# A two-layer state-space and mixture-of-experts kernel: softplus, tile transposes, pair sums and fillers are moved

**Profile.** The page is one execution under the profiler, slowest core; times in us unless marked ns, Lnnn a source line. Parts: engine busy times, 40 slices in busy tenths (PEclk is TensorE's granted clock), DMA queues, the critical chain, the costliest instruction groups (busy, mean ns, idle before and its releaser), DMA issues.

```text
span 156.9 us, 2124 instructions; the slowest of 8 cores (154.9 to 156.9 us)
## 1 busy us (share of the span) xinstructions
PE 135.6 (86%) x544; PEld 82.3 (52%) x544; DVE 127.4 (81%) x299; ACT 90.4 (58%) x205; POOL 81.0 (52%) x67
## 2 busy tenths in 40 slices
PE   6495667996698499759999999999999998999992
PEld 2263333432245254435556556556656744888892
DVE  0885999999997859999999999999973893678652
ACT  3248999889690125147668678677644431264540
POOL 3003157767684610504489989979978111036410
PEclk9958555899999999987999999999999999999999
DMA  5799999994000049972012023022022000000000
GB/s 144 167 309 335 330 282 323 325 337 182 0 0 0 0 159 299 326 257 96 2 67 71 4 67 67 0 67 67 4 67 67 2 0 0 0 4 2 0 0 33
DMA packets 7355, 17.50 MB, mean 112 GB/s; under 512 B 1072, under 2 KB 1840, under 8 KB 7344
## 3 DMA queue, kind: packets, MB, share of 16 engines
q1 hardware_dynamic: 7200, 17.24, 36.1%
q10 hardware_dynamic: 144, 0.13, 0.3%
HBM read 17.24 MB, written 0.13 MB: 111 GB/s over the span
## 4 chain that ended last, share of the span: by engine, by line
PE 66%; DVE 12%; ACT 7%; issue 5%; POOL 4%; DMA 4%; SPq 1%; DVEq 0%; POOLq 0%; ACTq 0%
PE ps_gu L1062 29%; PE ps_out L1092 16%; PE ps_out L982 4%; PE ps_t L1074 4%; DMA ctx_t<-ctx_in 4%; DVE state L1461 3%; POOL state L580 3%; PE ps_out L977 2%; ACT ps_decay L824 2%; PE ps_b L941 2%; PE ps_b L1062 2%; DVE cw L1416 1%; PE ps_b L957 1%; PE ps_out L968 1%; PE ps_x L924 1%
## 5 line engine op out<-in xcount | busy, mean ns | idle before, releaser
L1062 PE MATMUL ps_gu<-wide_raw,xn_next 128*128 128x512 f32 x88 | 43.3, 618 | 0.0
L644 POOL TENSOR_TENSOR wide_hl<-wide_raw,wide_hl 128x1024 fp32r<-128x1024 f32 x9 | 21.2, 2360 | 20.1 <-ACT wide_hl L723 20.1
L902 ACT ACTIVATE th<-ps_gu 128x256 f32<-128x256 f32 x29 | 11.1, 383 | 24.1 <-PE ps_gu L1062 24.1
L1062 PEld LDWEIGHTS ps_gu<-wide_raw,xn_next 128*128 128x128 f32 x88 | 16.3, 196 | 12.1 <-issue 11.6
L1092 PE MATMUL ps_out<-down_w,hid_t 128*128 128x256 f32 x88 | 22.5, 382 | 0.0
L580 POOL TENSOR_TENSOR state<-state,c_now 128x1024 f32<-128x1024 f32 (+1 forms) x9 | 17.9, 1995 | 7.9 <-DVE state L1461 7.9
L1473 DVE TENSOR_TENSOR_SCAN state<-ps_x,state 128x512 f32<-128x512 f32 x16 | 19.6, 1223 | 0.6
L1434 DVE SCALAR_TENSOR_TENSOR hid<-ps_gu,cw,th 128x128 f32<-128x128 f32 (+11 forms) x63 | 18.3, 335 | 0.9
L651 POOL TENSOR_TENSOR down_lo<-down_w,down_hi 128x512 fp32r<-128x512 f32 x9 | 11.5, 1282 | 13.0 <-ACT down_hi L723 13.0
L809 ACT ACTIVATE ps_x<-delta,a_neg 128x255 f32<-128x255 f32 x32 | 14.0, 473 | 5.3 <-DVE delta L1150 3.7
L1515 DVE SCALAR_TENSOR_TENSOR th<-th,ps_gu 128x256 f32<-128x256 f32 x29 | 11.9, 410 | 5.3 <-ACT th L902 5.1
(11 more groups left out here) (191 smaller groups left out, 240.7 us busy)
## 6 DMA issues: line engine op xcount, KB each, us to landing
wide_raw<-wide_in SPq DMA_DIRECT2D x20, 512.0 KB, 11.1
down_w<-down_in SPq DMA_DIRECT2D x20, 256.0 KB, 12.2
pack<-pack_in SPq DMA_DIRECT2D x2, 273.0 KB, 6.3
conv_w<-conv_in SPq DMA_DIRECT2D x2, 133.0 KB, 3.8
x<-x_in SPq DMA_DIRECT2D x1, 256.0 KB, 3.3
ctx_t<-ctx_in ACTq DMA_DIRECT2D x1, 129.5 KB, 2.8
ctx_t<-ctx_in SPq DMA_DIRECT2D x1, 129.5 KB, 5.5
out<-x_own SPq DMA_DIRECT2D x1, 128.0 KB, 1.9
```

The source lines that it names most:

```text
L644: nc.gpsimd.tensor_tensor(wide_hl[:, j, 0], wide_raw[:, j, 0], wide_hl[:, j, 1].bitcast(F32), ALU.subtract).then_inc(wide_lo_done, 1)
L1062: mm = pe.matmul(gu_bank(arg)[:], xn, w, start=(i == 0), stop=(i == len(prods) - 1))
```

**Starting point.**

| what | before |
|---|---|
| time, median of 3 runs | 158.94 us (158.75 to 159.88) |
| the profiled execution: its own time | 158.66 us |
| the profiled execution: span of the slowest core | 156.9 us |
| TensorE busy | 135.6 us (86%) |
| VectorE busy | 127.4 us (81%) |
| ScalarE busy | 90.4 us (58%) |
| GpSimd busy | 81.0 us (52%) |
| one copy of a weight half on ScalarE (L723, 128x1024) | 1052 ns |
| one subtraction of it on GpSimd (L644) | 2360 ns |

**Computes.**

```python
x = x + tanh(g_xattn[0]) * L0_xattn(ctx, layernorm(x))   # state-space layer, gated by silu(z)
x = x + tanh(g_ffn[0])   * L0_ffn(layernorm(x))          # 14 experts of 176, top 2, and a shared one of 352
x = x + tanh(g_xattn[1]) * L1_xattn(ctx, layernorm(x))
x = x + tanh(g_ffn[1])   * L1_ffn(layernorm(x))          # 16 experts of 128, top 2, and a shared one of 256

# in a state-space layer (B, C, dt are projections of u, u = silu(conv(in_proj(ctx))))
delta = softplus(dt_proj_w @ dt + dt_proj_b)
state = state * exp(delta * A) + (delta * u) * B         # step after step over 256 positions, 16 states
y = sum_n(state * C) + D * u;  y = y * silu(z)           # z = layernorm(x)
```

**Change tried.** Fillers: six in place of two between the two input projections, three in place of two after them. VectorE takes the statistics of x behind both convolutions and not ahead of them. VectorE adds the two halves of each pair of the last scan unit, and TensorE adds one product for each pair in place of two; the start of layer two's softplus goes between these additions. GpSimd's part of that softplus waits until the gating is done, and its end stands behind the split of B, ahead of the router's logits, and not in the third step of the FFN; `delta_u` goes from the fourth step to the third. In layer one's renormalisation tile 0 is normalised before tile 1's moments, and tile 1 is turned behind the first matmul of the first gate/up product. In layer two the picking of tile 0 goes behind the moments. The splitting of weights goes one step later (SPLIT_LAG).

```diff
-SPLIT_LAG, EARLY_DOWNS, DOWN_SLOTS = 2, 4, (7, 11, 15, 20)
+SPLIT_LAG, EARLY_DOWNS, DOWN_SLOTS = 3, 4, (7, 11, 15, 20)
             if y == 0 and k == 2:
-                o.append(("softplus_end", 1))
-            if y == 0 and k == 3:
                 o.append(("delta_u", 1))
...
                 elif what == "rest":
+                    pool.wait_ge(gated_done, NH)
                     softplus_rest(pool, nc.gpsimd, arg)
...
             in_proj(0)
-            keep_warm(ps_out[1], 2)
+            keep_warm(ps_out[1], 6)
             in_proj(1)
-            keep_warm(ps_out[1], 2)
+            keep_warm(ps_out[1], 3)
...
-                if g >= LAST_UNIT - 1:
-                    for h in (range(NH) if g < LAST_UNIT else reversed(range(NH))):
...
+                if g == LAST_UNIT:
+                    for n, h in enumerate(reversed(range(NH))):
+                        pe.wait_ge(pair_added, n + 1)
+                        mm = pe.matmul(ps_out[0][:, h * L:(h + 1) * L], ident, unit(g)[:, h, 0], start=False,
+                                       stop=(h == 0))
...
+            def turn_x(y, t):
+                pe.wait_ge(normed_done, NH * y + t + 1)
+                turn(turn_bank(t), [normed[:, t, d * P:(d + 1) * P] for d in range(NH)], xn_psum)
...
                 elif what == "turn_x":
-                    for t in range(TOKENS[arg]):
...
+                    turn_x(arg, 0)
...
                         mm = pe.matmul(gu_bank(arg)[:], xn, w, start=(i == 0), stop=(i == len(prods) - 1))
+                        if arg == i == 0:
+                            turn_x(0, 1)
...
             halve_conv(dve, nc.vector, 0)
+            conv(0)
+            silu_conv(0)
+            conv(1)
             dve.wait_ge(x_s, 16)
             for t in range(NH):
                 stats(Z_NORM[0] + t, x[:, t])
             for t in range(NH):
                 moments(Z_NORM[0] + t)
-            conv(0)
-            silu_conv(0)
-            conv(1)
...
             def late():
+                def add_pair(h):
+                    last = unit(LAST_UNIT)
+                    nc.vector.tensor_tensor(last[:, h, 0], last[:, h, 0], last[:, h, 1], ALU.add).then_inc(pair_added, 1)
+
+                dve.wait_ge(weighted_by_vector, 1)
+                add_pair(1)
+                softplus_start(1)
+                dve.wait_ge(weighted_by_pool, pool_weighted(LAST_UNIT))
+                add_pair(0)
...
-                softplus_start(1)
...
-                    if t:
-                        pick(0)
-                    moments(Z_NORM[1] + t, (lambda: shift(1, 0)) if t else None)
+                    moments(Z_NORM[1] + t)
+                pick(0)
+                shift(1, 0)
...
                     stats(X_NORM[y] + t, running(y, t))
+                    if t:
+                        normalise(X_NORM[y], normed[:, 0], running(y, 0)).then_inc(normed_done, 1)
                     moments(X_NORM[y] + t)
-                for t in ts:
-                    normalise(X_NORM[y] + t, normed[:, t], running(y, t)).then_inc(normed_done, 1)
+                last = len(ts) - 1
+                normalise(X_NORM[y] + last, normed[:, last], running(y, last)).then_inc(normed_done, 1)
...
                     else:
                         split_b(1, 2)
+                        softplus_part(1)
+                        softplus_end(1)
...
-                elif what == "softplus_end":
-                    softplus_part(1)
-                    softplus_end(1)
```

More of the change, by code:

```diff
@@ L408, in build @@
         summed = sem("summed")
+        pair_added = sem("pair_added")
         acc_done = sem("acc_done")
@@ L968, in add_up @@
                     pe.matmul(ps_out[0][:], ident, flat(skip[:, 0]), start=True, stop=False)
-                if g >= LAST_UNIT - 1:
-                    for h in (range(NH) if g < LAST_UNIT else reversed(range(NH))):
[L972 to L975, removed]
+                if g == LAST_UNIT:
[3 more added lines that the diff above has]
+                                       stop=(h == 0))
+                elif g == LAST_UNIT - 1:
+                    for h in range(NH):
+                        pe.wait_ge(weighted_by_pool, g + 1 + h)
                         for i in range(2):
                             mm = pe.matmul(ps_out[0][:, h * L:(h + 1) * L], ident, unit(g)[:, h, i], start=False,
-                                           stop=(g == LAST_UNIT and h == 0 and i == 1))
+                                           stop=False)
                 else:
@@ L1032, in _ @@
                 elif what == "turn_x":
-                    for t in range(TOKENS[arg]):
-                        pe.wait_ge(normed_done, NH * arg + t + 1)
-                        turn(turn_bank(t), [normed[:, t, d * P:(d + 1) * P] for d in range(NH)], xn_psum)
+                    turn_x(arg, 0)
                 elif what == "logits":
@@ L1176, in stats, with moments @@
                 nc.vector.bn_stats(stat[:, n], src).then_inc(stat_done, 1)
-            def moments(n, between=None):
+            def moments(n):
                 dve.wait_ge(stat_done, n + 1)
@@ L1182, in moments @@
                 nc.vector.bn_aggr(mv[:, n], stat[:, n]).then_inc(mv_done, 1)
-                if between:
-                    between()
                 dve.wait_ge(mv_done, n + 1)
```

**Outcome.** Faster: a run takes 1.1% less time than it did.

The kernel after takes 157.52 us (median of 8 runs, 157.41 to 158.11), the kernel before 159.41 us (8 runs, 158.63 to 160.13). The ratio is 0.989, with a 95% interval of 0.9858 to 0.9923: 1.1% faster, where 153.5 us were forecast.

What follows compares the result with a forecast made beforehand. TensorE, running products with hardly a gap from about 69 us to the first FFN's end, was taken as the bound there. Gains of 3.8 (FFN head) + 1.0 (start) + 0.6 (pair sums, transposes) = 5.4 us gave 153.5 us, range 152.0 to 155.6.

Steps and rivals of the forecast that it cites:

- The head of the first FFN: Before and at a gate/up product: ending layer two's delta ahead of the router frees decays and C's copy, gaining 3.8 us.
- the half-speed product: Gate/up product after TensorE's 2.60 us wait: 3.46 us where the same instructions take 1.94 us a step later, booked as gain.
- The rest of the first FFN: Slower case: nine weight copies of 1.05 us holding up TensorE lose 9.5 us, time 163 us; slower by over 1%: 0.03.
- The start: Input projections: four more fillers end x_proj about 1.5 us earlier, VectorE's later statistics give part back; 1.0 us gain.
- The half-speed projection: At the start, TensorE idles 2.04 us for the second context, then projects at half speed; with more fillers, full clock expected.
- Pair sums: Last scan unit: adding pairs on VectorE halves TensorE's additions, but VectorE adds itself and works beside GpSimd; 0.3 us gain.
- Tile 1's later transposes: Turning tile 1 later, with layer one's renormalisation, gains another 0.3 us.
- Layer two's normalisation: The second normalisation's new order was booked at 0.

**Why the prediction was wrong.**

The direction was right, the size was not: 5.4 us were forecast and 1.9 us measured (159.41 to 157.52 us, a ratio of 0.989, from 0.9858 to 0.9923), and the time lies 1.9 us above the upper end of the range, 155.6 us. The main cause of the outcome: two parts of the change, softplus ahead of the router and the later splitting of weights, gain 3.5 us at the head of the first FFN, the later splitting then costs 1.8 us over the rest of it, and the other parts gain and lose about the same. In the kernel before with just these two parts the time was 156.88 us against 158.65 us, a ratio of 0.988, as good as the whole change.

On the mean of the cores the kernel's last addition came 1.58 us earlier. From the router's logits to the tanh of the FFN's step 6 (of 22 steps, counted from 0) 3.97 us were gained, over steps 6 to 20 1.76 us lost, at the start 0.57 us lost, in layer two 0.18 us lost, and elsewhere 0.13 us gained.

**The head of the first FFN: near in size by luck, wrong in mechanism.** The forecast was 3.8 us: TensorE's wait of 2.60 us at its transposes, because ScalarE's copy of C waited for the softplus and the transposes for that copy, and 1.52 us for the gate/up product behind it, which ran at half speed, less 0.3 us. Measured from the router's logits to the tanh of step 6, the gain is 3.76 us on core 0 (18.79 to 15.03 us). But the softplus moved alone gave only 1.45 us of it. The copy of C came early and the transposes no longer waited, yet TensorE then stood 2.30 us at its next copy of B, which needs VectorE's first multiplications of layer two's scan. What bounds this stretch is VectorE's work from the logits to those multiplications. The softplus is 0.68 + 0.69 = 1.37 us of it; the other part is a stall of about 2 us that the prediction did not count. The router's weights, 28 columns, took 2.23 us on every core before, and 0.19 us after. They ended together with a GpSimd subtraction of 2.35 us that had started just ahead of them. Here are GpSimd's and VectorE's rows in the timeline of the kernel before (core 1):

```profile
62.46 2.35 POOL L644 TENSOR_TENSOR wide_hl<-wide_raw,wide_hl 128x1024 fp32r<-128x1024 f32 x1 [6.92 <-ACT wide_hl L723]
...
62.62 2.23 DVE L1416 SCALAR_TENSOR_TENSOR cw<-r_e,mask 128x28 f32<-128x28 f32 x1
```

The later splitting moves that subtraction away. Alone in the kernel before it gained 2.05 us up to step 6. The two gains add: 1.45 + 2.05 = 3.50 us, and both together without the rest of the change gave 3.50 us. The Trainium skill, page "SBUF — State Buffer", section "Who interferes with whom", says that a VectorE instruction with two SBUF inputs contends with a GpSimd instruction that reads SBUF, and that the one that comes second waits for all of the first. The rows agree: 62.46 + 2.35 = 64.81 us against 62.62 + 2.23 = 64.85 us.

The 1.52 us booked for the half-speed product were worth 0.33 us. All eight cores of the kernel before had the wait of 2.60 us, but the product ran slowly on five of them only; on core 1 the granted clock was 0.54 over its 3.46 us, near the lower of the two levels, 1.2 GHz. On core 0 it was 1.00, the product took 1.88 us, and TensorE then waited at the copy of B instead (the kernel before, core 0):

```profile
70.00 1.88 PE L1062 MATMUL ps_gu<-wide_raw,xn_next 128*128 128x512 f32 x4
...
73.08 0.38 PE L957 MATMUL ps_b<-bstack,sel 128*128 128x256 bf16 x2 [1.21 <-DVE state L1468]
```

Step 6 came 18.78 to 18.79 us after the logits on the three cores with the full clock and 19.11 to 19.12 us on the other five.

**The rest of the first FFN: the loss that was argued away.** The prediction named the way to lose: the weight copies of 1.05 us would share steps with the decays and the copies of C. It then held that ScalarE's spare time and TensorE's lead would absorb them. They cost 1.76 us: steps 6 to 20 took 43.28 us where they had taken 41.52 us. In the kernel before with the later splitting alone they took 43.32 us, so this part of the change makes it. ScalarE was busy 58% of the span, but average load doesn't decide here. TensorE's transposes share a PSUM bank with C and wait for C's copy in each pair of steps, and on ScalarE the weight copy now stands ahead of that copy. In three of the fourteen steps a down copy of 0.62 us stands there too, TensorE waits 0.30 us before its transposes, which start 0.09 us after C's copy ends, and the step takes 3.23 us where it took 2.80 us. With the down copies moved one step on, the fourteen steps took 41.93 us: 1.35 of the 1.76 us were this collision of two copies. Of the other 0.4 us, 0.3 us lie in the step behind step 6, 3.10 us where it took 2.80 us: there the transposes start 0.10 us after a copy of C that stood behind the weight copy alone, with the down copies moved or not.

**The start: forecast +1.0 us of gain, measured a loss of 0.57 us where layer one's scan begins.** The half-speed projection that the prediction read, 0.94 us for its first two matmul records, belonged to one core. The other seven cores of that execution took 0.68 us for the same records, and all 32 cores in the profiled executions of four other kernels with the same two fillers took 0.67 to 0.71 us. One core's chance was taken for the rule, and the six fillers save nothing on a usual core: the four instructions of x_proj, which were to end 1.5 us earlier, ended at 10.64 us before and at 10.71 us after on the mean of the cores. On the core where TensorE ran the six fillers at half speed they took 2.76 us and not 1.46 us, and the projection behind them started at 9.07 us, on the other cores at 7.5 to 8.4 us. The statistics of x, moved behind the second convolution, delay VectorE's next work on every core: once GpSimd had its part of the split of B into high and low parts done, VectorE took it up 0.7 to 1.2 us later, and before within 0.1 us. With the old start put back, layer one's scan began 0.81 us earlier on the mean of the cores. At the gating 0.42 us of that were left; the time, 157.4 us, could not be told from that of the whole change.

**Pair sums: forecast 0.3 us, measured nothing.** From VectorE's last half scan to the gating it was 3.46 us before (core 1) and 3.48 us after (core 3). GpSimd was still weighing the last unit, and the first pair sum ran into it. The timeline of the kernel after, core 3:

```profile
45.08 3.72 POOL L579 TENSOR_TENSOR state<-state,c_now 128x512 f32<-128x512 f32 x3 [0.96 <-DVE state L1478]
...
47.99 1.09 DVE L1244 TENSOR_TENSOR state<-state 128x256 f32<-128x256 f32 x1
...
49.34 0.41 DVE L1244 TENSOR_TENSOR state<-state 128x256 f32<-128x256 f32 x1
49.68 0.68 DVE L1253 SCALAR_TENSOR_TENSOR z_silu<-z_silu,z_normed 128x512 f32<-128x512 f32 x1
```

The first sum takes 1.09 us, the second, with GpSimd done at 48.80 us, 0.41 us. Before, the gating factor stood in that place and was held up instead, 1.47 us where it now takes 0.68 us. The gating waits 0.30 us for TensorE's additions where it waited 0.94 us, but VectorE's two sums take up what that saves.

**Tile 1's later transposes: forecast 0.3 us, measured 0.35 us.** From the gating to step 6 the whole change took 22.86 us on the mean of the cores, and the kernel before with softplus and splitting alone 23.21 us; the order of the tiles is the part that these two differ by in this stretch. Only 0.08 us of it show at the router: TensorE's product for the logits ends 7.44 us after the gating where it ended 7.89 us, but VectorE copies the logits 7.84 us after it where it was 7.92 us, since the softplus now stands ahead of that copy. On core 3 the delta runs until 58.57 us, and the logits are copied at 58.49 us, just as it drains. No run moved the tiles alone.

**Layer two's normalisation: forecast 0, measured 0.18 us of loss** from the last addition of the first FFN to the end, on the mean of the cores. The four kernels with the new order took 29.35 to 29.37 us for this stretch, the four with the old one 29.16 to 29.18 us. No run moved this order alone, and how it costs the time stays open.

**What to carry to other kernels.**

Before a stall in the slowest core's profile is booked as a gain, look for it on the other cores: a stall that one core of eight has may be chance, and one that all have, to the hundredth of a microsecond, is the program. When a wait is removed, ask which semaphore the same engine waits for next, and add up the work of the engine behind it; here it was VectorE, whose work from the logits on decided, whichever wait showed. And when a step is added to an engine with time to spare, look at what stands behind it in that engine's order and who waits for that in every step.

**What the runs showed of the hardware that was not expected.**

- An operation of VectorE on 28 columns (0.19 us) with both inputs in SBUF took 2.23 to 2.38 us when GpSimd had begun a subtraction of 2.35 us less than 0.2 us earlier, and ended within 0.05 us of it. Which operation is hit changes with the order: the router's weights in one kernel, the scaling ahead of them in another. `silu` and `hidden`, which read one input in PSUM, kept their 0.40 and 0.74 us beside the same GpSimd operation (the kernel before, core 1).
- After the same wait of 2.60 us, the same four matmul instructions took 1.88 us on three cores of one execution, at a granted clock of 1.00 on core 0, and 3.37 to 3.52 us on five, at 0.54 on core 1. It moved what followed by only 0.33 us, because TensorE had 1.20 to 1.21 us to wait there for VectorE.
- The six fillers of one execution took 1.46 us on four of the eight cores, 2.76 us on one, and 1.63 to 1.95 us on the other three.
